# A token mixer of a four-layer kernel, unrolled in half chunks, with its products spread over ScalarE and GpSimd

### What does this kernel compute?

```python
def mixer(x, time_decay, time_mix_k, time_mix_v, time_mix_r, Wk, Wv, Wr, Wo, ln_g, ln_b):
    x = _layernorm(x, ln_g, ln_b)              # x comes in already normalised once
    last_x = jnp.pad(x[:, :-1], ((0, 0), (1, 0), (0, 0)))
    k = (x * time_mix_k + last_x * (1.0 - time_mix_k)) @ Wk.T
    v = (x * time_mix_v + last_x * (1.0 - time_mix_v)) @ Wv.T
    r = (x * time_mix_r + last_x * (1.0 - time_mix_r)) @ Wr.T
    # over time: den = den * td + exp(k);  num = num * td + exp(k) * v
    #            wkv = num / (den + 1e-08),  td = exp(time_decay)
    return jax.nn.sigmoid(r) * wkv @ Wo.T
```

### Which lines change?

The hardware loop goes. The mixer's step is unrolled 16 times, each operation is made for one half of the channels, every half has semaphores of its own, and each engine has a new order with stages up to 8 steps apart. The mix becomes `old + mix * (new - old)`: GpSimd makes the difference, VectorE the mixes of k and r, ScalarE and GpSimd that of v. ScalarE copies v out of PSUM and GpSimd makes exp(k) * v. ScalarE adds 1e-8 to the denominator and GpSimd multiplies it by 1 + exp(-r). GpSimd also takes the variance scaling and the shift of the normalisation. k and r now share two PSUM banks, and two output tiles go into one bank. Core of the diff (the early return for a chunk out of range is left out of each function):

```diff
-                        dve.tensor_tensor(m_kv[:, c, :], m_ek[:, c, :], bank[4 + c][:, :], ALU.mult).then_inc(M["kv"], 1)
...
-                        dve.scalar_tensor_tensor(out=m_er[:, c, :], in0=den[:, c, :], scalar=1e-8, in1=m_er[:, c, :],
-                                                 op0=ALU.add, op1=ALU.mult).then_inc(M["dd"], 1)
...
-                            act.activation(m_old[j][:, c, :], y[:, c, 0:CH], ACT.Copy,
-                                           scale=onem[:, j, c:c + 1]).then_inc(M["old"], 1)
...
-            pipeline(dve, mix_step, NCH, 3, CPB)
...
+            def difference(n, c):
+                y = m_y[n % 2]
+                pool.wait_ge(MC["y"][c], n + 1)
+                if n % 2:
+                    pool.wait_ge(MC["carry"][c], n // 2 + 1)
+                else:
+                    pool.wait_ge(M["zero"], 1)
+                for name in ("mixk", "mixr", "mv"):
+                    wait(pool, MC[name][c], n)
+                pool.tensor_tensor(m_d[:, c, :], y[:, c, 1:CH + 1], y[:, c, 0:CH], ALU.subtract).then_inc(MC["d"][c], 1)
+
+            def mix_value(n, c):
+                pool.wait_ge(MC["mv"][c], n + 1)
+                pool.tensor_tensor(m_mix[1][:, c, :], m_mix[1][:, c, :], m_y[n % 2][:, c, 0:CH], ALU.add).then_inc(MC["mixv"][c], 1)
+
+            def weigh_value(n, c):
+                pool.wait_ge(MC["ek"][c], n + 1)
+                pool.wait_ge(MC["vc"][c], n + 1)
+                wait(pool, MC["num"][c], n)
+                pool.tensor_tensor(m_kv[:, c, :], m_ek[:, c, :], m_v[:, c, :], ALU.mult).then_inc(MC["kv"][c], 1)
+
+            def denominator(n, c):
+                pool.wait_ge(MC["de"][c], n + 1)
+                pool.wait_ge(MC["er1"][c], n + 1)
+                pool.tensor_tensor(m_er[:, c, :], m_de[:, c, :], m_er[:, c, :], ALU.mult).then_inc(MC["dd"][c], 1)
+
+            def ratio(n, c):
+                pool.wait_ge(MC["rec"][c], n + 1)
+                pool.wait_ge(MC["num"][c], n + 1)
+                for h in range(2):
+                    wait(pool, MH["o"][h], n)
+                pool.tensor_tensor(m_w[:, c, :], m_num[n % 2][:, c, :], m_rec[:, c, :], ALU.mult).then_inc(MC["w"][c], 1)
+
+            def residual(n, h):
+                x = xres[:, (2 * n + h) * 2 * D:(2 * n + h + 1) * 2 * D]
+                pool.wait_ge(MH["oc"][h], n + 1)
+                pool.tensor_tensor(x, x, m_o[:, 2 * h:2 * h + 2, :].rearrange("p i d -> p (i d)"), ALU.add).then_inc(MH["res"][h], 1)
+
+            for s in range(NCH + 8):
+                residual(s - 8, 0)
+                residual(s - 8, 1)
+                weigh_value(s - 5, 0)
+                mix_value(s - 4, 1)
+                denominator(s - 5, 1)
+                rstd(s - 1)
+                ratio(s - 6, 1)
+                ratio(s - 6, 0)
+                difference(s - 3, 1)
+                difference(s - 3, 0)
+                denominator(s - 5, 0)
+                weigh_value(s - 4, 1)
+                shift(s - 1)
+                mix_value(s - 3, 0)
...
+            def scaled(n, c):
+                act.wait_ge(MC["d"][c], n + 1)
+                for o in range(DC):
+                    wait(act, MC["v"][o], n)
+                act.activation(m_mix[1][:, c, :], m_d[:, c, :], ACT.Copy, scale=bvec[:, 2, c:c + 1]).then_inc(MC["mv"][c], 1)
+
+            def exp_key(n, c):
+                act.wait_ge(MC["k"][c], n + 1)
+                wait(act, MC["kv"][c], n)
+                wait(act, MC["den"][c], n)
+                act.activation(m_ek[:, c, :], bank[c][:, :], ACT.Exp).then_inc(MC["ek"][c], 1)
+
+            def copy_value(n, c):
+                act.wait_ge(MC["v"][c], n + 1)
+                wait(act, MC["kv"][c], n)
+                act.activation(m_v[:, c, :], bank[2 + c][:, :], ACT.Copy).then_inc(MC["vc"][c], 1)
+
+            def exp_gate(n, c):
+                act.wait_ge(MC["r"][c], n + 1)
+                wait(act, MC["rec"][c], n)
+                act.activation(m_er[:, c, :], bank[c][:, :], ACT.Exp, scale=-1.0).then_inc(MC["er"][c], 1)
+
+            def gate_plus_one(n, c):
+                act.wait_ge(MC["er"][c], n + 1)
+                act.activation(m_er[:, c, :], m_er[:, c, :], ACT.Identity, bias=ones[:, :]).then_inc(MC["er1"][c], 1)
+
+            def den_eps(n, c):
+                act.wait_ge(MC["den"][c], n + 1)
+                wait(act, MC["dd"][c], n)
+                act.activation(m_de[:, c, :], m_den[:, c, :], ACT.Identity, bias=tiny[:, :]).then_inc(MC["de"][c], 1)
+
+            def copy_out(n, h):
+                act.wait_ge(MH["o"][h], n + 1)
+                wait(act, MH["res"][h], n)
+                act.activation(m_o[:, 2 * h:2 * h + 2, :].rearrange("p i d -> p (i d)"), bank[6 + h][:, :],
+                               ACT.Copy).then_inc(MH["oc"][h], 1)
+
+            for s in range(NCH + 8):
+                gate_plus_one(s - 6, 0)
+                exp_key(s - 5, 0)
+                copy_value(s - 5, 1)
+                normalise(s - 3, 1)
+                scaled(s - 4, 0)
+                copy_value(s - 5, 0)
+                den_eps(s - 5, 1)
+                exp_gate(s - 5, 1)
+                scaled(s - 4, 1)
+                copy_out(s - 7, 0)
+                gate_plus_one(s - 5, 1)
+                normalise(s - 2, 0)
+                exp_gate(s - 5, 0)
+                exp_key(s - 4, 1)
+                copy_out(s - 7, 1)
+                affine(s - 3, 1)
+                den_eps(s - 5, 0)
+                carry(s - 3, 1)
+                affine(s - 3, 0)
+                carry(s - 3, 0)
...
+            def project(n, j, o):
+                for c in range(DC):
+                    pe.wait_ge(MC[("mixk", "mixv", "mixr")[j]][c], n + 1)
+
+                if j == 0:
+                    wait(pe, MC["er"][o], n)
+                elif j == 1:
+                    wait(pe, MC["vc"][o], n)
+                else:
+                    pe.wait_ge(MC["ek"][o], n + 1)
+                w = wT[("bk", "bv", "br")[j]][0]
+                for c in range(DC):
+                    m = pe.matmul(bank[(0, 2, 0)[j] + o][:, :], w[:, c, o * P:(o + 1) * P], m_mix[j][:, c, :],
+                                  start=(c == 0), stop=(c == DC - 1))
+                m.then_inc(MC[("k", "v", "r")[j]][o], 1)
+
+            def project_out(n, h):
+                for c in range(DC):
+                    pe.wait_ge(MC["w"][c], n + 1)
+                wait(pe, MH["oc"][h], n)
+                for i in (2 * h, 2 * h + 1):
                     for c in range(DC):
-                        for i in range(TPC):
-                            m = pe.transpose(bank[c][:, i * P:(i + 1) * P], m_xn[:, i, c * P:(c + 1) * P], ident[:, :])
-                        m.then_inc(M["xT"], 1)
-                project(1, "bv", "kv")
-                project(2, "br", "er")
-                if t3.ok:
-                    if not edge or t3.n + 2 < NCH:
-                        pe.wait_ge(M["y"], DC * (t3.n + 3))
-                    pe.wait_ge(M["w"], DC * (t3.n + 1))
-                    for i in range(TPC):
-                        wait(pe, M["oc"], TPC * t3.n + i - 1)
-                        for c in range(DC):
-                            m = pe.matmul(bank[i % 2][:, 0:D], m_w[:, c, i * P:(i + 1) * P], wT["bo"][0][:, c, :],
-                                          start=(c == 0), stop=(c == DC - 1))
-                        m.then_inc(M["o"], 1)
-            pipeline(pe, mix_step, NCH, 3, CPB)
+                        m = pe.matmul(bank[6 + h][:, i % 2 * D:(i % 2 + 1) * D], m_w[:, c, i * P:(i + 1) * P], wT["bo"][0][:, c, :],
+                                      start=(c == 0), stop=(c == DC - 1))
+                m.then_inc(MH["o"][h], 1)
+
+            for s in range(NCH + 8):
+                project(s - 4, 0, 0)
+                project(s - 4, 1, 1)
+                project(s - 4, 1, 0)
+                project(s - 4, 2, 1)
+                project(s - 4, 2, 0)
+                turn(s - 2, 0)
+                turn(s - 2, 1)
+                project_out(s - 6, 0)
+                project_out(s - 6, 1)
+                project(s - 3, 0, 1)
...
+            def mix(n, j, c):
+                dve.wait_ge(MC["d"][c], n + 1)
+                for o in range(DC):
+                    wait(dve, MC["k" if j == 0 else "r"][o], n)
+                dve.scalar_tensor_tensor(out=m_mix[j][:, c, :], in0=m_d[:, c, :], scalar=bvec[:, 1 + j, c:c + 1],
+                                         in1=m_y[n % 2][:, c, 0:CH], op0=ALU.mult,
+                                         op1=ALU.add).then_inc(MC["mixk" if j == 0 else "mixr"][c], 1)
+
+            def scan(n, c, acc, last, src, name):
+                start = 0.0
+                if n % 2:
+                    dve.wait_ge(MC[name][c], n)
+                    start = last[:, c, CH - 1:CH]
+                dve.tensor_tensor_scan(acc[:, c, :], td[:, c:c + 1].broadcast_to([P, CH]), src[:, c, :], start,
```

(144 more changed lines are left out.)

98 lines of the change are left out of this document (10 added, 88 removed).

### What does the profiler show before the change?

How to read it: one execution, slowest core, us unless ns; L and a number is a source line. 1 busy time by engine, 2 the same in 40 slices (tenths; PEclk the granted TensorE clock), 3 DMA queues, 4 the chain that set the end, 5 groups by cost and what they waited for, 6 DMA issues and landing times. The chain is left out here.

```text
span 1037.4 us, 21459 instructions
## 1 busy us (share of the span) xinstructions
PE 900.0 (87%) x7942; PEld 733.1 (71%) x7942; DVE 848.3 (82%) x1448; ACT 536.2 (52%) x896; POOL 508.9 (49%) x703
## 2 busy tenths in 40 slices
PE   3799999999998489999999677677752899999998
PEld 3688888888887369888988634343421689888887
DVE  5687887787777489999998669989874799999986
ACT  2567777767766344444443385445512444444432
POOL 4346446321210477777775302424225677777753
PEclk9999999999999699999999889999886899999999
DMA  9100000000000000000000000000000000000000
GB/s 297 36 2 2 3 2 3 3 2 2 2 3 2 1 1 1 2 1 1 1 1 1 1 1 0 1 1 0 0 0 1 0 17 21 16 21 21 21 21 32
DMA packets 14627, 14.12 MB, mean 14 GB/s; under 512 B 2498, under 2 KB 14272, under 8 KB 14528
## 3 DMA queue, kind: packets, MB, share of 16 engines
q1 hardware_dynamic: 14528, 12.79, 4.0%
HBM read 8.59 MB, written 4.19 MB: 12 GB/s over the span
## 5 line engine op out<-in xcount | busy, mean ns | idle before, releaser
L246 PE MATMUL psum<-guT_hi,f_hi 128*128 128x512 f32 (+1 forms) x384 | 156.9, 409 | 14.0 <-DVE f_lo L1102 14.0
L417 POOL TENSOR_TENSOR f_y<-f_in,f_inv 128x960 f32<-128x960 f32 (+2 forms) x72 | 118.5, 1646 | 57.6 <-DVE f_inv L1135 57.6
L248 PE MATMUL psum<-guT_hi,f_lo 128*128 128x512 f32 (+1 forms) x384 | 145.6, 379 | 0.0
L247 PE MATMUL psum<-guT_lo,f_hi 128*128 128x512 f32 (+1 forms) x384 | 145.6, 379 | 0.0
L425 POOL TENSOR_TENSOR f_q<-f_q,f_s 128x960 f32<-128x960 f32 (+2 forms) x72 | 118.6, 1647 | 5.0 <-DVE f_q L1151 5.0
L616 ACT ACTIVATE f_hi<-psum 128x1024 fp32r<-128x1024 f32 x56 | 57.5, 1026 | 87.6 <-PE psum L812 87.6
L1270 DVE TENSOR_REDUCE a_max<-psum 128x4 f32<-128x512 f32 x128 | 84.8, 685 | 18.7 <-PE psum L957 18.7
L596 ACT ACTIVATE f_in<-xres,f_small 128x256 f32<-128x256 f32 x64 | 38.5, 602 | 117.0 <-POOL f_small L401 117.0
L246 PEld LDWEIGHTS psum<-guT_hi,f_hi 128*128 128x128 f32 x384 | 73.2, 191 | 35.8 <-DVE f_lo L1102 26.8
L705 ACT ACTIVATE a_E<-a_E 128x512 f32<-128x512 f32 x128 | 76.9, 627 | 39.1 <-DVE a_E L1279 38.7
L246 PE MATMUL psum<-dnT_hi,f_hi 128*128 128x256 f32 x320 | 90.1, 282 | 3.2 <-DVE xres L1179 3.2
(11 more groups left out here) (204 smaller groups left out, 2571.2 us busy)
## 6 DMA issues: line engine op xcount, KB each, us to landing
xres<-in_L_attn_a_x_dram SPq DMA_DIRECT2D x8, 512.0 KB, 6.2
out_dram<-xres SPq DMA_DIRECT2D x32, 128.0 KB, 1.7
dn_nat<-in_L_ffn_w_down_dram SPq DMA_DIRECT2D x1, 704.0 KB, 9.7
gu_nat<-in_L_ffn_w_gate_dram SPq DMA_DIRECT2D x1, 640.0 KB, 7.1
gu_nat<-in_L_ffn_w_up_dram SPq DMA_DIRECT2D x1, 640.0 KB, 8.2
aq_nat<-in_L_attn_a_Wq_dram SPq DMA_DIRECT2D x1, 256.0 KB, 4.3
ak_nat<-in_L_attn_a_Wk_dram SPq DMA_DIRECT2D x1, 256.0 KB, 4.5
av_nat<-in_L_attn_a_Wv_dram SPq DMA_DIRECT2D x1, 256.0 KB, 4.9
```

The source lines that it names most:

```text
L246: pe.matmul(dst, lhs[0], rhs[0], start=first, stop=False)
L247: pe.matmul(dst, lhs[0], rhs[1], start=False, stop=False)
L248: return pe.matmul(dst, lhs[1], rhs[0], start=False, stop=last)
L417: pool.tensor_tensor(blocks(f_y[g % 2][:, c]), blocks(f_in[g % 2][:, c]), per_block(f_inv[:, b], b.stop - b.start), ALU.mult).then_inc(F[" ...
```

### What were the times without the change?

| | before |
|---|---|
| time, median of 3 (lowest to highest) | 1041.96 us (1038.27 to 1043.87) |
| the profiled execution | 1039.24 us |
| its span in the trace | 1037.4 us |
| busy over the span: PE, DVE, ACT, POOL | 87%, 82%, 52%, 49% |
| mixer, first statistics to first statistics of the next layer | 589.62 to 792.31 us |
| busy a chunk in 638.04 to 724.1 us (four chunks): PE, DVE, ACT, POOL | 16.4, 21.0, 12.4, 7.8 us |

### What happened to the run time?

The edit saved 1.2% of the run time.

| | before | after |
|---|---|---|
| time, median (lowest to highest) | 1040.12 us (1037.93 to 1043.87), 4 runs | 1027.63 us (1025.97 to 1028.65), 4 runs |
| ratio after to before, 95% interval | | 0.9875 (0.9837 to 0.9912) |
| the profiled execution, its span | 1039.24, 1037.4 us | 1026.67, 1024.8 us |
| mixer, first statistics to first statistics of the next layer | 202.7 us | 193.1 us |
| of it: VectorE busy, idle | 160.7, 42.0 us | 160.8, 32.3 us |

The kernel became 12.5 us faster. 9.6 us of the difference of the two spans lie in the mixer; 3.0 us lie outside it, where both kernels issue the same matrix and vector work; that is less than the 5.9 us by which the executions of the kernel before differ among themselves, and is not put down to the change.

A forecast was written before the change was run, and what follows sets the result against it. The prediction took the mixer's pace to pass from VectorE to GpSimd, TensorE just behind: seven periods save 14 us, fill and drain add 2, so 1042 - 14 + 2 = 1030 us; it predicted 1029 us, range 1011 to 1049 us.

The forecast's parts named there:

- VectorE sets the pace before: In the mixer before the change, VectorE's operations sum to 84.1 us over four chunks, 21.0 a chunk, with almost no idle time.
- VectorE loses 4.4 us a chunk of 512 tokens and keeps 16.6: In the mixer, two of six mixes, both value products, both denominator products and two small operations leave VectorE.
- The pace passes to GpSimd, at 18.6 us of work, and is 20.2 us a chunk: In the mixer, GpSimd receives eight products and small ones; with some 1.5 us of disturbance the period is near 20.2 us.
- ScalarE loses four copies and gains four: In the mixer, ScalarE's lost and gained copies are of like size, so it stays at about 12.4 us a chunk.
- Fill and drain cost 2 us more: At the mixer's ends, more stages and hand-overs a chunk, partly offset by half chunks overlapping, make fill and drain 2 us longer.
- Waits in GpSimd's fixed order: In the mixer's slower outcome, 5 us covers residual and small work, plus these waits; the period is then 23 us.
- the forecast's slower outcome: GpSimd's mixer products nearly always take the disturbed 1.61 us: period 23 us, time 1050 us; slower by over 0.5%: chance 0.17.
- The two engines disturb each other, at a price of 1.5 us a chunk, all of it GpSimd's: In the mixer, a GpSimd product took 1.61 us beside the mixes; about 1.5 us a chunk goes into the 20.2 us period.

### Why was the prediction right in its time and wrong in its steps?

The time was forecast at 1029 us (13 us less than the 1042 it started from) and measured at 1027.63, 12.5 us less. The way to it was right in part only, and that the two agree so closely is luck: a relief that did not come, a better pace and a dearer drain nearly cancel.

- *VectorE sets the pace before.* Right: it was busy 160.7 of 202.7 us of the mixer, TensorE next with 136.9.
- *VectorE loses 4.4 us a chunk of 512 tokens and keeps 16.6.* This step failed. The operations did leave, worth 35.0 us in eight chunks at their durations of before, but VectorE stayed busy for 160.8 us, 20.1 a chunk. The mixes that stayed went from 0.77 to 1.43 us each and the scans from 1.33 to 1.67, because GpSimd now worked beside them. I had seen the disturbance from one side only, in a GpSimd product of 1.61 us, and had put 1.5 us a chunk on GpSimd for it; VectorE's own loss is about 34 us in all, 4.3 a chunk. In the kernel before, six added GpSimd products a chunk, which nobody waited for, made VectorE busy 37.2 us longer with the same instructions and the kernel 40.9 us slower.
- *The pace passes to GpSimd, at 18.6 us of work, and is 20.2 us a chunk.* This step failed too. GpSimd did get 156.5 us, 19.6 a chunk, but VectorE remained the busier engine; in 60 us of the steady stretch the two were busy 60.0 (VectorE) and 59.6 us (GpSimd). The pace became 19.5 us; near the number, from another cause.
- *ScalarE loses four copies and gains four.* Miscounted: six scaled copies of the mixes leave and six operations come (two scaled differences, two copies of v, two sums with 1e-8). That it stays about even was right: 97.8 us busy before, 93.4 after.
- *Fill and drain cost 2 us more.* Mis-sized: the mixer outside the seven steps from the first chunk's exp(k) to the last one's takes 9.1 us more (56.3 against 47.2). The larger gain in the pace, 7 x 2.7 = 18.7 us where 14 were forecast, made up for a part. Another 3.0 us fell outside the mixer, which the change doesn't touch; no cause is shown for them, and they are within the 5.9 us by which executions of the kernel before differ.
- *Waits in GpSimd's fixed order*, named in the forecast's slower outcome without a price of their own. They were there: the one buffer of scale and shift held GpSimd back. With two buffers the same kernel took 1015.21 us, 12.4 us less.
- *The two engines disturb each other, at a price of 1.5 us a chunk, all of it GpSimd's.* VectorE's share was put at nothing; it is the 4.3 us a chunk above.

The main cause of the measured gain: in the new order, the mix of v and the two products (exp(k) times v, and the denominator's) were taken off VectorE. This is worth 13.8 us by the medians (1041.4 us with all three put back, 1027.63 without them; 10.8 us in the mixers of the profiled executions, 203.9 against 193.1), though at VectorE's durations of before they were worth 31.6 us. The mix of v is the bulk: taken off as well, it makes 1031.67 from 1041.4 us (197.1 from 203.9 us of mixer). The rest of the change, the order in half chunks with the difference and the small normalisation work on GpSimd, is worth nothing by itself (ratio 1.0006, 0.9987 to 1.0025): VectorE idles 13.9 us less and is busy 15.1 us more. Writing out the loop is worth nothing either (ratio 0.9992). In the full change the two sides cancel to the same busy time, and the gain shows as idle time: 42.0 to 32.3 us. Moving the work in the old order wasn't tried, and which part of the drain grew wasn't looked into. The added GpSimd products show that the interference is causal. In the changed kernel the mixes, with the same operands, follow GpSimd's load: 1434 ns each, 1295 with the 16 denominator products taken off GpSimd again, 1142 with the 16 value products off it too, 908 with the 16 additions of the mix of v off it as well (there the mean is over 48 mixes). The timeline says the same: two mixes take 1.39 us beside an idle GpSimd and 3.18 beside a working one. That no part of the longer mixes has another reason isn't shown.

The Trainium skill, page "Perfetto Trace Analysis", section "Optimizing Scalar/DVE Operations", warns that VectorE and GpSimd share an SBUF read port, so that offloading between the two might not help. This trace agrees in VectorE's busy time, 160.7 us before and 160.8 after; the kernel still gained 12.5 us.

### What carries over to other kernels?

Before an operation is moved from VectorE to GpSimd, sort what stays on VectorE: here the operations with two SBUF inputs paid for the GpSimd products beside them (a scan 2.22 us for 1.25), so price them at both durations that the trace shows, alone and beside GpSimd, and place GpSimd's work beside reciprocals, statistics and reads of PSUM. After such a change compare VectorE's busy time in the stage and not its list of instructions. Look also for a tiny operation with a large idle time ahead of it, even where the profile calls it "issue": a few columns of a second buffer were worth as much here as the whole change.

### What did the runs show of the hardware?

Beside GpSimd products of 512 columns a VectorE scan took 2.22 us (alone 1.25) and a product of two SBUF inputs 1.59 (0.67), and each GpSimd product 1.92 (1.26). These single durations are those without GpSimd work beside the VectorE operation, and the 1.26 us that of a GpSimd product beside a reciprocal. A reciprocal (3.3 us), the statistics of 256 columns (0.41 us) and a product with one input in PSUM (0.65 us) took the same either way. Both engines lost at once, where I had priced GpSimd's loss alone. Working side by side gained little: in the 11.52 us of six added products VectorE did four scans and most of two denominator products, which one after another would have taken about 13.7 us (an estimate: 6 x 1.26 + 4 x 1.25 + 1.7 x 0.67).
